# Preparing the int8 feed-forward layer's rows on GpSimd and inside its own loop, and folding the first attention's gate into its values

**Profile.** How to read it: one execution, slowest core, us unless ns; L and a number is a source line. 1 busy time by engine, 2 the same in 40 slices (tenths; PEclk the granted TensorE clock), 3 DMA queues, 4 the chain that set the end, 5 groups by cost and what they waited for, 6 DMA issues and landing times.

```text
span 749.5 us, 18735 instructions
## 1 busy us (share of the span) xinstructions
PE 585.8 (78%) x5775; PEld 487.8 (65%) x5775; DVE 537.3 (72%) x2104; ACT 393.6 (53%) x1004; POOL 293.6 (39%) x345
## 2 busy tenths in 40 slices
PE   0881664997799999779997374997999868899980
PEld 0771223876599899647675264995666657899980
DVE  4798996787977777838888663786798875456671
ACT  0675782983244444246664153773766523767740
POOL 4802461000000000054660657666866435764442
PEclk9995685995799999959999567998999965999995
DMA  6127005000000000000000122453300022232423
GB/s 176 25 51 297 0 2 186 2 3 7 8 22 21 14 21 14 0 1 3 3 2 3 45 79 77 125 173 97 107 3 2 3 77 68 65 89 65 121 68 91
DMA packets 48112, 41.52 MB, mean 55 GB/s; under 512 B 12414, under 2 KB 42652, under 8 KB 47772
## 3 DMA queue, kind: packets, MB, share of 16 engines
q1 hardware_dynamic: 43420, 30.79, 14.2%
q0 software_dynamic: 4608, 9.68, 3.8%
HBM read 24.19 MB, written 16.24 MB: 54 GB/s over the span
## 4 chain that ended last, share of the span: by engine, by line
PE 57%; DVE 22%; issue 6%; POOL 5%; ACT 4%; DMA 3%; SPq 2%; DVEq 0%; POOLq 0%; ACTq 0%
PE ps L1763 11%; PE ps L1168 8%; PE ps L1773 5%; PE ps L768 4%; POOL expert_rows L1843 3%; PE ps L778 2%; PE ps L791 2%; PE ps L1187 2%; PE ps L1185 2%; PE ps L1186 2%; PE ps L816 2%; PE ps L784 2%; DVE hs_col L937 1%; DVE space L932 1%; PE ps L821 1%
## 5 line engine op out<-in xcount | busy, mean ns | idle before, releaser
L628 POOL TENSOR_SCALAR xn<-x,moments,rstd 128x128 f32<-128x128 f32 x32 | 25.4, 794 | 208.8 <-DVE rstd L619 207.1
L1763 PE MATMUL ps<-space,xT 128*128 128x128 f32 (+1 forms) x800 | 106.9, 283 | 0.0
L1763 PEld LDWEIGHTS ps<-space,xT 128*128 128x128 f32 (+1 forms) x800 | 99.1, 194 | 0.1
L1325 DVE SCALAR_TENSOR_TENSOR x<-ps,ew,x 128x128 f32<-128x128 f32 x272 | 76.4, 344 | 28.2 <-PE ps L1168 25.0
L1843 POOL DMA_INDIRECT expert_rows<-sent,slot x64 | 62.1, 970 | 63.8 <-DVE slot L1564 45.5
L1610 DVE TENSOR_TENSOR space<-sg,ps 128x256 f32<-128x256 f32 x120 | 41.4, 372 | 52.7 <-PE ps L1773 44.8
L1168 PE MATMUL ps<-w_dn,space 128*128 128x128 f32 x544 | 73.2, 282 | 4.8 <-DVE space L1341 4.8
L1168 PEld LDWEIGHTS ps<-w_dn,space 128*128 128x128 f32 x544 | 69.1, 193 | 10.6 <-DVE space L1341 5.8
L1856 POOL DMA_INDIRECT expert_results<-space,b_to x62 | 59.3, 957 | 42.1 <-DVE b_to L1605 28.1
L1220 ACT ACTIVATE space<-ps 128x512 f32<-128x512 f32 x64 | 38.2, 598 | 58.2 <-PE ps L1187 57.9
L1693 ACT COPY xT<-w_block 128x512 f32 (+1 forms) x80 | 55.9, 698 | 15.8 <-issue 11.8
(11 more groups left out here) (308 smaller groups left out, 1499.0 us busy)
## 6 DMA issues: line engine op xcount, KB each, us to landing
expert_rows<-w_block SPq DMA_DIRECT2D x2, 2700.0 KB, 11.5
space<-expert_rows SPq DMA_DIRECT2D x80, 67.5 KB
x_split<-expert_results SPq DMA_DIRECT2D x16, 256.0 KB, 3.8
w_block<-in_L_ffn_w_dram SPq DMA_DIRECT2D x2, 1024.0 KB, 6.7
space<-in_L_ffn_w_dram SPq DMA_DIRECT2D x32, 64.0 KB, 1.9
space<-in_L_ffn_W_dram SPq DMA_DIRECT2D x32, 64.0 KB, 2.1
space<-in_L_ffn_W_dram SPq DMA_DIRECT2D x8, 176.0 KB, 2.5
w_block<-in_L_ffn_w_dram SPq DMA_DIRECT2D x2, 512.0 KB, 8.6
```

Of the source, the lines that this page charges most:

```text
L1325: last = dve.scalar_tensor_tensor(x[:, t, :], ps[:, BANK_Y[g % 2], P * j:P * j + P], ew[:, t, bass.ds(n.n, 1)], x[:, t, :], ALU.mult, ALU.add)
L1763: last = pe.matmul(ps[0:size, bank[s % 2], P * c:P * c + P], b_w[:, s % 2, W * k + off:W * k + off + size], b_xT[:, s % 2, :], start=True, ...
```

**Timings so far.**

- median of 3 runs: 750.53 us (747.59 to 752.0)
- the profiled execution's own time: 751.27 us
- its span: 749.5 us
- TensorE busy: 585.8 us (78%)
- VectorE busy: 537.3 us (72%)
- ScalarE busy: 393.6 us (53%)
- GpSimd busy: 293.6 us (39%)

**Reference program.**

```python
def _act_quant(x):
    scale = 127.0 / jnp.clip(jnp.max(jnp.abs(x), axis=-1, keepdims=True), 1e-05)
    xq = jnp.clip(jnp.round(x * scale), -128.0, 127.0) / scale
    ...
def _bitlinear(x, w):
    return jnp.einsum('bsi,oi->bso', _act_quant(x), _weight_quant(w))
gate = jax.nn.silu(_bitlinear(x, w_gate))
up = _bitlinear(x, w_up)
return _bitlinear(gate * up, w_down)
...
x = x + jnp.tanh(g_xattn[0]) * _L0_xattn_ref(_layernorm(x, axis=-1), ctx_768, ctx_768, ...)
x = x + jnp.tanh(g_ffn[0]) * _L0_ffn_ref(_layernorm(x, axis=-1), L0_ffn_w_gate, ...)
x = x + jnp.tanh(g_xattn[1]) * _L1_xattn_ref(_layernorm(x, axis=-1), ctx_768, ...)
```

**Modification.** Quads 0 and 1 are normalised and rounded by GpSimd while the first attention still runs: it takes the inverse root with a power, and the rest in five multiplications, additions and subtractions of a whole quad; VectorE finds the largest values between them. Quad 2 is normalised by GpSimd as well, quad 3 by VectorE; the rest of both is done in steps 0 to 10 of the loop, on VectorE, ScalarE and TensorE. The context's variances are aggregated tile by tile in the first attention and their roots are taken by GpSimd. The gate of the first attention is multiplied into the values as they are copied, in place of a multiplication per tile; its statistics follow two steps earlier. The third weight is copied by VectorE instead of ScalarE, a first Silu on one column stands ahead of the copies, and GpSimd's rounding in the loop becomes a subtraction of two tensors. Clearing that later layers need moves behind the int8 loop on GpSimd.

```diff
-                    if A.L == 0:
-                        dve.tensor_scalar(rgate[:, o.par:o.par + 1], rinv[:, o.par, 0:1], gates[:, 0:1], None, ALU.mult).then_inc(normed, 1)
...
-                        dve.scalar_tensor_tensor(x[:, i.t, :], ps[:, 5, 0:P], rgate[:, r:r + 1], x[:, i.t, :],
+                        dve.scalar_tensor_tensor(x[:, i.t, :], ps[:, 5, 0:P], rinv[:, r, 0:1], x[:, i.t, :],
...
-                    dve.tensor_copy(v1[:, i.t, :], p_v[:, 0:P]).then_inc(v_copied, 1)
+                    if A.L == 0:
+                        dve.tensor_scalar(v1[:, i.t, :], p_v[:, 0:P], gates[:, 0:1], None, ALU.mult).then_inc(v_copied, 1)
+                    else:
+                        dve.tensor_copy(v1[:, i.t, :], p_v[:, 0:P]).then_inc(v_copied, 1)
...
+                if A.L == 0:
+                    if (i := at(1)) is not None:
+                        dve.wait_ge(ctx_stats, i.t + 1)
+                        dve.bn_aggr(moments[:, 1, i.t, :], stats[:, 1, i.t, :]).then_inc(ctx_aggregated, 1)
+                    if (i := at(7)) is not None and i.t in (3, 7, 11):
+                        dve.wait_ge(x_stats, i.t + 1)
+                        aggregate(dve, i.t // 4)
+                    if (i := at(9)) is not None and i.t in (3, 7):
+                        measure_quad(dve, i.t // 4)
+            tile_steps(dve, body, ATT_DEPTH if A.L else 6)
...
+        def quantise_quad(pool, g):
+            some = slice(4 * g, 4 * g + 4)
+            rows = xn_all[:, some, :]
+            link = [3 * g]
+            def linked(ins):
+                link[0] += 1
+                ins.then_inc(xq_link, 1)
+                pool.wait_ge(xq_link, link[0])
+            linked(pool.tensor_tensor(rows, x[:, some, :], quad_wide(moments[:, 0, some, 0]), ALU.subtract))
+            pool.tensor_tensor(rows, rows, quad_wide(rstd[:, 0, some]), ALU.mult).then_inc(xq_normed, 1)
+            if g == 2:
+                return
+            rounding = round_col[:, 0:1].unsqueeze(2).broadcast_to([P, 4, P])
+            pool.wait_ge(xq_normed, g + 1)
+            pool.wait_ge(xq_asked, g + 1)
+            linked(pool.tensor_tensor(rows, rows, quad_wide(q_top[:, 2, some]), ALU.mult))
+            linked(pool.tensor_tensor(rows, rows, rounding, ALU.add))
+            pool.tensor_tensor(xq[:, some, :], rows, rounding, ALU.subtract).then_inc(xq_ready, 1)
+        def context_roots(pool):
+            pool.wait_ge(ctx_aggregated, TILES)
+            pool.tensor_scalar(nr_a[:, 1, :], moments[:, 1, :, 1], EPS, None, ALU.add).then_inc(ctx_rooted, 1)
+            pool.wait_ge(ctx_rooted, 1)
+            pool.tensor_tensor(rstd[:, 1, :], nr_a[:, 1, :], minus_half[:, 0:1].broadcast_to([P, TILES]), ALU.pow).then_inc(ctx_rooted, 1)
+        def qff_rows_pool(pool):
+            for g in range(4):
+                if g == 2:
+                    context_roots(pool)
+                quad_roots(pool, g, ROOTED["int8"] + g + 1)
+                if g < 3:
+                    quantise_quad(pool, g)
+        def measure_quad(dve, g):
+            some = slice(4 * g, 4 * g + 4)
+            dve.wait_ge(xq_normed, g + 1)
+            linked_ln(dve, dve.tensor_reduce(q_top[:, 0, some], xn_all[:, some, :], AX.X, ALU.max, apply_absolute_value=True))
+            linked_ln(dve, dve.tensor_scalar(q_top[:, 1, some], q_top[:, 0, some], EPS, 1.0 / 127.0, ALU.max, ALU.mult))
+            dve.reciprocal(q_top[:, 2, some], q_top[:, 1, some]).then_inc(xq_asked, 1)
         def qff_vector(dve):
             dve.wait_ge(x_stats, TILES)
-            dve.wait_ge(ctx_stats, TILES)
-            norm_roots(dve, 0)
-
-            def normalise(g):
-                some = slice(4 * g, 4 * g + 4)
-                for t in range(4 * g, 4 * g + 4):
-                    ins = dve.tensor_scalar(xn_all[:, t, :], x[:, t, :], moments[:, 0, t, 0:1], rstd[:, 0, t:t + 1],
-                                            ALU.subtract, ALU.mult)
-                linked_ln(dve, ins)
-                linked_ln(dve, dve.tensor_reduce(q_top[:, 0, some], xn_all[:, some, :], AX.X, ALU.max, apply_absolute_value=True))
-                linked_ln(dve, dve.tensor_scalar(q_top[:, 1, some], q_top[:, 0, some], EPS, 1.0 / 127.0, ALU.max, ALU.mult))
-                dve.reciprocal(q_top[:, 2, some], q_top[:, 1, some]).then_inc(xq_asked, 1)
-
-            def quantise(g):
-                dve.wait_ge(xq_scaled, g + 1)
-                dve.tensor_scalar(xq[:, 4 * g:4 * g + 4, :], xn_all[:, 4 * g:4 * g + 4, :], -ROUND, None, ALU.add).then_inc(xq_ready, 1)
-            for g in range(4):
-                normalise(g)
-                if g:
-                    quantise(g - 1)
-            quantise(3)
-
-            for k in range(2):
-                ins = dve.tensor_scalar(q_gu[:, :, k], q_top[:, 1, :], q_mean[:, k:k + 1], None, ALU.mult)
+            aggregate(dve, 3)
+            for n in range(2):
+                ins = dve.tensor_scalar(q_gu[:, 0:8, n], q_top[:, 1, 0:8], q_mean[:, n:n + 1], None, ALU.mult)
             ins.then_inc(q_gu_ready, 1)
-            norm_roots(dve, 1)
+            dve.wait_ge(qw_turned, 4)
+            dve.tensor_copy(qw[:, 2, :], p16[:, 2048:2560]).then_inc(qw_step, 1)
             dve.wait_ge(q_gu_ready, 1)
+            def last_quads(t):
+
+                if t == 2:
+                    dve.wait_ge(quad_rooted, ROOTED["int8"] + 4)
+                    for j in range(12, TILES):
+                        ins = dve.tensor_scalar(xn_all[:, j, :], x[:, j, :], moments[:, 0, j, 0:1], rstd[:, 0, j:j + 1],
+                                                ALU.subtract, ALU.mult)
+                    ins.then_inc(xq_normed, 1)
+                if t in (0, 3):
+                    g = 2 if t == 0 else 3
+                    some = slice(4 * g, 4 * g + 4)
+                    measure_quad(dve, g)
+                    for n in range(2):
+                        ins = dve.tensor_scalar(q_gu[:, some, n], q_top[:, 1, some], q_mean[:, n:n + 1], None, ALU.mult)
+                    ins.then_inc(q_gu_ready, 1)
+                if t in (4, 8):
+                    g = 2 if t == 4 else 3
+                    dve.wait_ge(xq_scaled, g - 1)
+                    dve.tensor_scalar(xq[:, 4 * g:4 * g + 4, :], xn_all[:, 4 * g:4 * g + 4, :], -ROUND, None, ALU.add).then_inc(xq_late, 1)
...
+                if (i := at(0)) is not None:
+                    last_quads(i.t)
             tile_steps(dve, body, QFF_DEPTH)
...
-                    pool.tensor_scalar(hq[:, r, :], hq_t[:, r, :], -ROUND, None, ALU.add).then_inc(hq_ready, 1)
+                    pool.tensor_tensor(hq[:, r, :], hq_t[:, r, :], round_col[:, 0:1].broadcast_to([P, INNER]), ALU.subtract).then_inc(hq_ready, 1)
...
-        def qff_turn_weights(act):
-            for n in range(3):
+        def qff_copy_rows(act, g):
+            act.wait_ge(xq_turned, g + 1)
+            bank = (7, 4, 4, 4)[g]
+            act.copy(xqT[:, 4 * g:4 * g + 4, :], p16[:, 1024 * (bank - 4):1024 * (bank - 4) + 512].rearrange("p (t q) -> p t q", q=P)).then_inc(xq_copied, 1)
+        def qff_scalar(act):
+            act.activation(early[:, :], round_col[:, :], ACT.Silu)
+            for n in range(2):
                 act.wait_ge(qw_turned, n + 2)
-                act.copy(qw[:, n, :], p16[:, 1024 * (n % 2):1024 * (n % 2) + 512]).then_inc(qw_copied, 1)
-        def qff_scalar(act):
-            def scale(g):
-                act.wait_ge(xq_asked, g + 1)
-                for t in range(4 * g, 4 * g + 4):
-                    ins = act.activation(xn_all[:, t, :], xn_all[:, t, :], ACT.Identity, bias=round_col[:, 0:1], scale=q_top[:, 2, t:t + 1])
-                ins.then_inc(xq_scaled, 1)
-            scale(0)
-            for g in range(4):
-                if g < 3:
-                    scale(g + 1)
-                act.wait_ge(xq_turned, g + 1)
-                act.copy(xqT[:, 4 * g:4 * g + 4, :], p16[:, 1024 * (g % 2):1024 * (g % 2) + 512].rearrange("p (t q) -> p t q", q=P)).then_inc(xq_copied, 1)
+                act.copy(qw[:, n, :], p16[:, 1024 * n:1024 * n + 512]).then_inc(qw_copied, 1)
+            for g in range(2):
+                qff_copy_rows(act, g)
             act.wait_ge(q_gu_ready, 1)
+            def last_quads(t):
+                if t in (2, 5):
+                    g = 2 if t == 2 else 3
+                    act.wait_ge(xq_asked, g + 1)
+                    for j in range(4 * g, 4 * g + 4):
+                        ins = act.activation(xn_all[:, j, :], xn_all[:, j, :], ACT.Identity, bias=round_col[:, 0:1], scale=q_top[:, 2, j:j + 1])
+                    ins.then_inc(xq_scaled, 1)
+                if t in (6, 10):
+                    qff_copy_rows(act, 2 if t == 6 else 3)
             def body(at):
                 if (i := at(2)) is not None:
...
+        def qff_turn_rows(pe, g):
+            bank = (7, 4, 4, 4)[g]
+            if g < 2:
+                pe.wait_ge(xq_ready, g + 1)
+            else:
+                pe.wait_ge(xq_late, g - 1)
```

(109 more changed lines are left out.)

1 line of the change is left out of this document (removed).

**Forecast.** The prediction took VectorE to bound the kernel where the change acts, in the preparation and the int8 loop. It summed 750.5 - 16.5 + 6.5 to about 740.5 us and predicted 740.0 us, range 735 to 745.5.

**Effect.** Run time went down by 1.0%.

The changed kernel takes 741.05 us (738.83 to 743.05, 4 runs) where the kernel before took 749.06 us (745.91 to 752.0, 4 runs). The ratio is 0.9896, with a 95% interval of 0.9857 to 0.9934.

The account below looks back on a forecast made before the run.

Parts of the forecast that it names:

- 5.5 us in place of 22.07, so 16.5 us leave the path.: Between first attention and int8 loop: transposes, copies, two matmuls and a Silu replace VectorE's serial preparation, 16.5 us less.
- The loop therefore grows by about 6.5 us: In the int8 loop of 16 tiles: work moved into it makes it about 6.5 us longer than 38.73 us.
- 5 of VectorE: In the loop: quad 3's normalisation, two searches, two roundings and small scale operations add an estimated 5 us on VectorE.
- 1.5 of steps in which ScalarE holds it up: In the loop: ScalarE's added 4.5 us mostly fits its 9.3 us slack; 1.5 us allowed for holding VectorE up.
- In the first attention ... I count nothing.: In the first attention: VectorE loses about 5 us of per-tile operations and gains about 5 us of aggregations and searches; net zero.
- The loss that I named as the danger: GpSimd's whole-quad operations run slowly or slow VectorE, so loop and attention give back 17 us more, making 757 us.

**Why the prediction was right, and which terms were off.**

The main cause of the gain is the one forecast: the int8 layer's preparation left the path between attention and loop, because two quads of the rows (four tiles of 128 rows each) are done by GpSimd during the attention, while the other two are finished inside the loop. That stretch fell from 22.1 to 5.7 us. With the same GpSimd work begun only after the attention it took 22.2 us, and the kernel 758.9 us beside 751.3 us for the kernel before in the same comparison (ratio 1.012). The early Silu, the copies, the work moved into the loop and the other edits were all present in that slower kernel, so without the overlap they gain nothing; what each of them adds on top of it wasn't isolated. Of the 16.4 us that left the path, 8.1 came back, 4.5 in the attention and 3.6 in the loop and the roots behind it. Point by point:

- **"5.5 us in place of 22.07, so 16.5 us leave the path."** The size held (5.7, 16.4), the reason did not. I had counted transposes, copies, two matmuls and a Silu in series. What ended the stretch was GpSimd: the context's roots, with a power of 2.93 us, stood in its queue ahead of quad 2, whose search VectorE makes before its first product of the loop. With the context's roots moved to the end of that queue the stretch fell to 4.57 us.
- **"The loop therefore grows by about 6.5 us", 5 of VectorE and 1.5 of steps in which ScalarE holds it up.** Right in kind, too large: it grew by 3.6. VectorE's busy time in the loop and the roots behind it rose by 3.8 us (38.14 to 41.95); 1.3 us of the 5 that I had put into the loop, quad 2's search and scales, ran ahead of it instead (65.74 to 67.0). The ScalarE part was zero: without its two scalings of 1.65 us the stretch of 46.49 us stayed at 46.50, and without VectorE's pieces it fell to 42.77, against 42.91 before.
- **"In the first attention ... I count nothing."** This step failed: the attention took 41.33 us instead of 36.80. I set the time that VectorE saves against the time that it gains, as if only its sum of work counted. Three things were missed, and they overlap:
  - What VectorE saved was not to be had. With neither searches nor GpSimd's quads in the attention it still took 37.62 us, since VectorE then idled 0.31 us in every second tile, waiting for TensorE's product. The next limit, waits through ScalarE and TensorE, let a tile pass every 1.94 us, where VectorE without a gap had taken 1.98 before.
  - Each search holds the step of the tile in which it stands: alone, the two added 2.5 us (40.13).
  - GpSimd's whole-quad operations hold VectorE: alone, they added 2.4 us (39.98), though they are no work of VectorE's: its busy time rose by 2.45 us (30.29 to 32.74) with the same 171 operations. One normalisation that takes 0.32 us lasted 1.02 us, to the end of the GpSimd operation under way. I had asked whether GpSimd had room (it had, from 37 to 62 us), not what it does to VectorE when both run.
  - Both together added 3.7 us. TensorE's clock took a part: behind the second search, where TensorE had idled 1.25 us, its granted clock averaged 0.54 of full speed over the last 3.3 us of the attention, about the lower of its two levels (1.2 GHz of 2.4), and the pair of matmuls that makes one tile's output took 0.80 us instead of 0.49. With only the searches or only GpSimd's quads it fell too, to 0.50, but for no more than the last 1.4 us, so each of the two single costs holds some of it. Before, and with neither in the attention, the clock stayed at 1.00 to the end.
- **The total.** Terms of -16.5, 0 and +6.5 gave 740.5 from 750.5, a gain of 10; measured were -16.4, +4.5 and +3.6, and the time fell by 8.0, from 749.06 to 741.05 us, well inside the range. Two errors, +4.5 missed in the attention and 2.9 too many in the loop, partly cancelled, and the kernel before, measured 1.4 us faster than the sum took it, hid most of the rest. The closeness of the total is in part luck. The loss that I named as the danger, GpSimd slowing VectorE, was real, at 2.4 us instead of the 17 it would have taken.

How the 3.7 us of searches and GpSimd's operations divide where they overlap, and how much of that is the clock alone, wasn't isolated.

**What to carry to other kernels.**

Moving work off the path into a stretch that another engine seems to have free pays for what it leaves (16.4 us here) and costs what it does to the stretch it enters (4.5 and 3.6 us): estimate both from that stretch's own limit. Before counting a removed operation as a gain, see which wait comes next behind that engine; here 0.2 us per tile turned into a wait for TensorE. In a queue that runs in order, put what the next stage waits for first: the context's roots, done at 62.08 and waited for only behind the bias row at 113.49, 51 us later, held the loop for 1.15 us.

**What the runs showed of the hardware.**

Some VectorE operations stop while GpSimd works on two tensors in SBUF. In these traces the normalisation (SBUF to SBUF, f32), the sum with the bias row and a 128x4 multiplication did: 1.02 us in place of 0.32, 0.74 in place of 0.28, and 1.20 for a pair in place of 0.33, each until the GpSimd operation of 1.04 us was over. A 128x1 operation at 84.40 kept its 0.14 us under GpSimd's rounding from 84.19 to 85.23. The Trainium skill, "SBUF — State Buffer", section "Who interferes with whom", says that VectorE and GpSimd share a pair of SBUF ports and that, where a VectorE operation uses that pair, "Whoever issues first gets the shared pair for the whole instruction"; the trace agrees with that for these operations. Under GpSimd's scaling of a weight by one column it held only some of the time: a normalisation at 32.35, beside such a scaling from 30.93 to 32.94, lasted 0.66 us, but one at 26.37, beside another from 25.11 to 27.15, kept its 0.31, and no run here shows why.

A power on GpSimd is dear and grows with its columns: 1.03 to 1.05 us for 128x4 and 2.93 us for 128x16, where a subtraction of 128x512 takes 1.04. For 16 columns VectorE's twelve steps from the variance to the same root took 2.5 us ahead of the first attention (11.90 to 14.38), little less than the power.
